# Table loads in 112 and 13 partitions, a later place for two layers, and a last tile by chunks, in an embedding and MLP tower

**Trace summary.** One profiled execution on the slowest core, in us unless ns is written; L12 is line 12 of the kernel. 1 busy time (PEld: TensorE's weight loads), 2 busy tenths in 40 slices (PEclk: granted clock), 3 DMA queues, 4 the chain that ended last, 5 costly groups with the idle time before them and its releaser, 6 DMA issues.

```text
span 432.5 us, 8533 instructions
## 1 busy us (share of the span) xinstructions
PE 381.8 (88%) x3220; PEld 369.0 (85%) x3220; DVE 212.7 (49%) x215; ACT 196.2 (45%) x291; POOL 283.4 (66%) x296
## 2 busy tenths in 40 slices
PE   0077888888999999999999999999999999998867
PEld 0067787878998999899989998999999998998866
DVE  1355858655654555556555646564646553502000
ACT  1123537352745374546454554455454646444211
POOL 4767857777777777777777777777777777710000
PEclk9999999999999999999999999999999999999966
DMA  5544713242424242434243424342333323320200
GB/s 130 165 159 135 209 44 83 70 96 68 102 63 96 69 90 73 89 78 89 72 84 78 83 77 83 79 83 79 74 87 79 82 65 91 72 49 1 40 12 1
DMA packets 70660, 35.48 MB, mean 82 GB/s; under 512 B 56357, under 2 KB 64661, under 8 KB 70642
## 3 DMA queue, kind: packets, MB, share of 16 engines
q0 software_dynamic: 9216, 18.89, 17.2%
q1 hardware_dynamic: 60906, 14.29, 15.4%
q10 hardware_dynamic: 520, 2.05, 1.2%
HBM read 29.22 MB, written 5.98 MB: 81 GB/s over the span
## 4 chain that ended last, share of the span: by engine, by line
PE 82%; DMA 7%; ACT 7%; SPq 2%; issue 1%; DVE 0%; ACTq 0%
PE ps_t L686 32%; PE ps_g L718 23%; PE ps_m L745 9%; PE ps_t L706 6%; DMA featT<-in_tbl_dram 6%; PE ps_m L757 6%; ACT featT L520 3%; PE ps_g L745 2%; ACT featT L512 2%; PE ps_id L669 2%; PE ps_m L766 2%; DMA gram_dram<-gout 1%; PE ps_g L757 1%; SPq L314 1%; SPq L324 1%
## 5 line engine op out<-in xcount | busy, mean ns | idle before, releaser
L385 POOL DMA_INDIRECT emb<-in_tbl_dram,idx x288 | 282.5, 981 | 96.1 <-issue 85.0
L418 DVE TENSOR_TENSOR onehot<-ps_id,row 125x1024 fp32r<-125x1024 f32 (+3 forms) x136 | 153.4, 1187 | 64.4 <-PE ps_id L669 59.9
L686 PE MATMUL ps_t<-onehot,tab_h 125*128 125x256 f32 (+1 forms) x562 | 148.2, 300 | 16.5 <-DVE tab_l L429 12.2
L686 PE MATMUL ps_t<-onehot,tab_l 125*128 125x256 f32 (+1 forms) x562 | 142.7, 290 | 0.0
L686 PEld LDWEIGHTS ps_t<-onehot,tab_h 125*128 125x128 f32 x562 | 112.5, 200 | 18.0 <-issue 16.2
L686 PEld LDWEIGHTS ps_t<-onehot,tab_l 125*128 125x128 f32 x562 | 112.7, 200 | 0.0
L718 PEld LDWEIGHTS ps_g<-featT 128*108 128x108 f32 x1024 | 98.7, 175 | 8.4 <-ACT featT L512 6.1
L718 PE MATMUL ps_g<-featT 128*108 128x108 f32 x1024 | 100.7, 259 | 5.3 <-ACT featT L512 5.1
L512 ACT COPY featT<-ps_t 128x512 f32<-128x512 f32 (+1 forms) x96 | 91.5, 1022 | 9.4 <-PE ps_t L706 9.1
L520 ACT COPY featT<-ps_t 128x256 f32<-128x256 f32 x64 | 38.4, 710 | 97.4 <-PE ps_t L686 97.4
L436 DVE COPY gout<-ps_g 108x864 f32<-108x864 f32 x32 | 33.9, 1058 | 71.8 <-PE ps_g L718 68.7
(11 more groups left out here) (51 smaller groups left out, 190.0 us busy)
## 6 DMA issues: line engine op xcount, KB each, us to landing
gram_dram<-gout SPq DMA_DIRECT2D x64, 91.1 KB
emb<-in_tbl_dram,idx POOLq DMA_INDIRECT x288, 2.6
z_raw<-gram_dram SPq DMA_DIRECT2D x32, 58.5 KB
emb<-in_r_dense_features_dram SPq DMA_DIRECT2D x16, 64.0 KB, 2.0
gout<-in_tbl_dram ACTq DMA_DIRECT2D x2, 500.0 KB
z_raw<-gram_dram SPq DMA_DIRECT2D x16, 52.0 KB
early<-in_W_pairs_dram SPq DMA_DIRECT2D x1, 702.0 KB
featT<-in_tbl_dram SPq DMA_DIRECT2D x1, 625.0 KB
```

The lines of the kernel that those rows point to most:

```text
L385: pool.indirect_dma_start(emb[:, b, k, x, :], None, tables[n - 1][:, :], bass.IndirectOffsetOnAxis(ap=idx[:, b, n - 1:n], axis=0),).then_i ...
L418: nc.vector.tensor_tensor(onehot[:, buffer(x, e), 0:c, 0:w].bitcast(fp32r), numbers, mine, ALU.is_equal).then_inc(s_onehot, 1)
L686: last = nc.tensor.matmul(out, part[:, FIRST[x] + e * c + k, :].bitcast(fp32r), onehot[:, buffer(x, e), k, 0:width(x, i)].bitcast(fp32r), ...
```

**Old kernel.**

- time, median of 3 runs: 434.23 us (434.13 to 434.75)
- the profiled execution: 434.27 us, span 432.5 us
- TensorE matmuls busy: 381.8 us, 88%
- GpSimd busy: 283.4 us, 66%; 288 gathers of 981 ns, and 85.0 us of issue between them
- last gather: begins at 379.34 us, takes 0.94 us
- VectorE, ScalarE busy: 212.7 us, 196.2 us
- DMA from 24 to 28 us: 0.47 of the 16 engines' time, 165 GB/s
- queue of ScalarE, four of the tables: 520 packets, 2.05 MB, 1.2% of 16 engines' span
- 24 products of layer 1 from 385.79 us: 2.95 us

**Computes.**

```
e = stack([tbl_f[ids[:, f]] for f in range(26)], axis=1)     # 2048 x 26 x 128, fp32
c = concat([dense[:, None, :], e], axis=1)                   # 2048 x 27 x 128
inter = einsum('bnd,bmd->bnm', c, c)[:, triu_i, triu_j]      # 351 pairs of each sample
h = concat([dense, inter, dense], axis=1)                    # 2048 x 607
h = relu(h @ W_top1 + b_top1)                                # 512
h = relu(h @ W_top2 + b_top2)                                # 256
y = h @ W_top3                                               # 2048 x 1
```

**Patch.** Each resident table is loaded by two DMAs, of 112 and of 13 partitions, and all of them by SyncE (before, ScalarE issued four of the eight). Layers 2 and 3 of pair 6 move from the middle of pair 7 to behind the last gram. Of the last tile, half of the four stores of the gram are issued by ScalarE, each of the three chunks of `z_raw` has a semaphore of its own, the chunks are split one by one, and TensorE multiplies them as they come, the dense part first; layer 2 follows ReLU by ReLU, and the last two columns of y are copied at once.

```diff
+    LP, SPLIT = 125, 112
-        def load_table(eng, x):
-            eng.dma_start(raw[x], tables[LOOK[x] - 1].rearrange("(p c) d -> p (c d)", c=LC[x])).then_inc(s_table[x], 16)
+            def load_table(x):
+                source = tables[LOOK[x] - 1].rearrange("(p c) d -> p (c d)", c=LC[x])
+                sp.dma_start(raw[x][0:SPLIT], source[0:SPLIT]).then_inc(s_table[x], 16)
+                sp.dma_start(raw[x][SPLIT:LP], source[SPLIT:LP]).then_inc(s_table[x], 16)
...
-            load_table(sp, 4)
-            load_table(sp, 6)
+            for x in range(NA, NL):
+                load_table(x)
             load_idx(0, 1)
             load_dense(0, 1)
-            load_table(sp, 0)
-            load_table(sp, 2)
+            for x in range(NA):
+                load_table(x)
...
-                for j in range(LANES):
-                    sp.dma_start(lanes[j], gout[N * j:N * (j + 1), j]).then_inc(s_scr, 16)
+                last = final(i) and b == 1
+                for j in range(LANES // 2 if last else LANES):
+                    store_lane(sp, b, j)
...
-            split_pairs(PAIRS - 1, 1)
+            for c in range(ZC):
+                dve.wait_ge(s_last_zh, c + 1)
+                nc.vector.tensor_tensor(z_l[0:ZP, c, P:2 * P].bitcast(fp32r), z_raw[:, c, P:2 * P],
+                                        z_h[0:ZP, c, P:2 * P], ALU.subtract).then_inc(s_last_zl, 1)
...
-            for x in (5, 7, 1, 3):
-                load_table(act, x)
...
-                    relu2(i - 1)
                     transposes(1, 4, i)
                     for u in (1, 3):
                         gram(i, 1, u)
-                    take_y(i - 1)
+                    act.wait_ge(s_gram_v, 2 * TILES)
+                    act.wait_ge(s_gram_a, 2 * TILES)
+                    act.wait_ge(s_zld[1], 64 * (PAIRS - 1))
+                    for j in range(LANES // 2, LANES):
+                        store_lane(act, 1, j)
...
             all_pairs(act, pair)
+            relu2(PAIRS - 2)
             last_relu1(0)
-            split_pairs(PAIRS - 1, 1)
+            take_y(PAIRS - 2)
+            for c in range(ZC):
+                act.wait_ge(s_last_z[c], 32 if c == ZC - 1 else 16)
+                nc.scalar.copy(z_h[0:ZP, c, P:2 * P].bitcast(fp32r), z_raw[:, c, P:2 * P]).then_inc(s_last_zh, 1)
             last_relu2(0)
-            last_y(0)
             last_relu1(1)
             last_relu2(1)
-            last_y(1)
+            last_y()
...
                     transposes(1, 3, i)
-                    layer2(i - 1, 0)
-                    layer2(i - 1, 1)
                     transposes(1, 4, i)
-                    layer3(i - 1)
...
+            def last_layer1():
+                for zz in (ZC,) + tuple(range(ZC)):
+                    if zz < ZC:
+                        pe.wait_ge(s_last_zh, zz + 1)
+                        pe.wait_ge(s_last_zl, zz + 1)
+                    rows = P if zz == ZC else ZP
+                    for c in range(HC1):
+                        for k, (w, z) in enumerate(((w1_h, z_h), (w1_l, z_h), (w1_h, z_l))):
+                            last = nc.tensor.matmul(out1(PAIRS - 1, c, 1),
+                                                    w[0:rows, zz, c * P:(c + 1) * P].bitcast(fp32r),
+                                                    z[0:rows, zz, P:2 * P].bitcast(fp32r),
+                                                    start=(zz == ZC and k == 0), stop=(zz == ZC - 1 and k == 2))
+                        if zz == ZC - 1:
+                            last.then_inc(s_last1, 1)
+
+            def last_layer2():
+                for c in range(HC1):
+                    pe.wait_ge(s_last_h1, HC1 + c + 1)
+                    for c2 in range(HC2):
+                        last = nc.tensor.matmul(out2(PAIRS - 1, c2, 1), w2_sb[:, c, c2 * P:(c2 + 1) * P],
+                                                h1[:, c, P:2 * P], start=(c == 0), stop=(c == HC1 - 1))
+                last.then_inc(s_last2, 1)
+
             all_pairs(pe, pair)
-            for b in range(2):
-                if b:
-                    pe.wait_ge(s_gram_v, 2 * TILES)
-                    pe.wait_ge(s_gram_a, 2 * TILES)
-                for c in range(HC1):
-                    layer1(PAIRS - 1, c, b)
-                if not b:
-                    pe.wait_ge(s_gram_v, 2 * TILES)
-                    pe.wait_ge(s_gram_a, 2 * TILES)
-                for c2 in range(HC2):
-                    layer2(PAIRS - 1, c2, b)
-                pe.wait_ge(s_y, PAIRS - 1 + b)
-                layer3(PAIRS - 1, b)
+            for c2 in range(HC2):
+                layer2(PAIRS - 2, c2)
+            for c in range(HC1):
+                layer1(PAIRS - 1, c, 0)
+            layer3(PAIRS - 2)
+            pe.wait_ge(s_gram_v, 2 * TILES)
+            pe.wait_ge(s_gram_a, 2 * TILES)
+            for c2 in range(HC2):
+                layer2(PAIRS - 1, c2, 0)
+            last_layer1()
+            pe.wait_ge(s_y, PAIRS - 1)
+            layer3(PAIRS - 1, 0)
+            last_layer2()
+            layer3(PAIRS - 1, 1)
```

More of the change, by code:

```diff
@@ L47, in dlrm_tower_kernel @@
     HC1, HC2 = H1 // P, H2 // P
-    LP = 125
+    LP, SPLIT = 125, 112
     A, BB = (4, 6, 11, 13), (16, 17, 18, 19)
@@ L163, in dlrm_tower_kernel @@
         s_zld = [sem(f"s_zld{b}") for b in range(2)]
+        s_last_z = [sem(f"s_last_z{c}") for c in range(ZC)]
         s_ident0, s_ident, s_ident16, s_row0, s_row, s_ids16, s_wsum = (
@@ L174, in dlrm_tower_kernel @@
         s_zd_h, s_zd_l, s_zp_h, s_zp_l = sem("s_zd_h"), sem("s_zd_l"), sem("s_zp_h"), sem("s_zp_l")
+        s_last_zh, s_last_zl = sem("s_last_zh"), sem("s_last_zl")
         s_last1, s_last_h1, s_last2, s_last_h2, s_last3 = (
@@ L270, in out1 @@
         def out1(i, c, b=None):
-            if b is not None:
-                bank = ps_g[:, 0, c // 2] if b else ps_t[:, c // 2]
-                return bank[:, c % 2 * P:(c % 2 + 1) * P]
+            if b == 0:
+                return ps_t[:, c // 2, c % 2 * P:(c % 2 + 1) * P]
+            if b == 1:
+                return (ps_t[:, c] if c < 2 else ps_g[:, 0, c - 2])[:, 0:P]
             return ps_m[:, c % 2 * 2 * P:(c % 2 + 1) * 2 * P]
         def out2(i, c, b=None):
-            if b is not None:
-                return ps_g[:, 1, b, c * P:(c + 1) * P]
+            if b == 0:
+                return ps_g[:, 1, 0, c * P:(c + 1) * P]
+            if b == 1:
+                return ps_id[:, 0, 0:P] if c else ps_g[:, 1, 1, 0:P]
             return ps_m[:, c * 2 * P:(c + 1) * 2 * P]
@@ L282, in columns, with store_lane @@
             return slice(0, 2 * P) if b is None else slice(b * P, (b + 1) * P)
-        def load_table(eng, x):
-            eng.dma_start(raw[x], tables[LOOK[x] - 1].rearrange("(p c) d -> p (c d)", c=LC[x])).then_inc(s_table[x], 16)
+        def store_lane(eng, b, j):
+            eng.dma_start(scr[b].rearrange("(n m j g) -> j n m g", n=N, m=N, j=LANES)[j],
+                          gout[N * j:N * (j + 1), j]).then_inc(s_scr, 16)
         @block.sync
@@ L311, in rearrange_gram @@
                     reach(s_zld[b], 64 * i)
-                lanes = scr[b].rearrange("(n m j g) -> j n m g", n=N, m=N, j=LANES)
-                for j in range(LANES):
-                    sp.dma_start(lanes[j], gout[N * j:N * (j + 1), j]).then_inc(s_scr, 16)
+                last = final(i) and b == 1
+                for j in range(LANES // 2 if last else LANES):
+                    store_lane(sp, b, j)
                 reach(s_scr, 64 * (t + 1))
@@ L325, in rearrange_gram @@
                                  cells[n0 * (N + 1):n1 * (N + 1)].rearrange("(n e) s -> n e s", e=N + 1)
-                                 [:, 1:SKEW + 1]).then_inc(s_zld[b], 16)
+                                 [:, 1:SKEW + 1]).then_inc(s_last_z[c] if last else s_zld[b], 16)
                 sp.dma_start(z_raw[ZP - SKEW:ZP, ZC - 1, cols],
-                             cells[SKEW + 1:SKEW * (N + 1):N + 1]).then_inc(s_zld[b], 16)
+                             cells[SKEW + 1:SKEW * (N + 1):N + 1]).then_inc(s_last_z[ZC - 1] if last else s_zld[b], 16)
             load_idx(0, 0)
@@ L363, in _ @@
             rearrange_gram(PAIRS - 1, 1)
-            sp.wait_ge(s_y, PAIRS + 1)
+            sp.wait_ge(s_y, PAIRS)
             sp.dma_start(y.rearrange("(p t) o -> p (t o)", t=TILES), y_sb[:]).then_inc(s_out, 16)
@@ L503, in round_table @@
             def round_table(x):
-                act.wait_ge(s_table[x], 16)
+                act.wait_ge(s_table[x], 32)
                 cs = slice(FIRST[x], FIRST[x] + LC[x])
@@ L566, in last_relu1 @@
                 for c in range(HC1):
-                    if c % 2 == 0:
-                        act.wait_ge(s_last1, 2 * b + c // 2 + 1)
+                    act.wait_ge(s_last1, c + 3 if b else c // 2 + 1)
                     nc.scalar.activation(h1[:, c, columns(b)], out1(PAIRS - 1, c, b), ACT.Relu,
@@ L578, in last_relu2, with last_y @@
```

(5 more changed lines are left out.)

**After the run.** New time over old: 0.954, so faster.

The changed kernel takes 414.4 us (median of 4 runs, 413.12 to 416.27) against 434.49 us for the kernel before: a ratio of 0.954, 95% interval 0.9501 to 0.9578. The forecast was 413.7 us. The profiled execution has a span of 412.5 us, 20.0 us less than before.

A forecast was written before the change was run, and what follows sets the result against it. It took TensorE and the nearly as full GpSimd to bound the loop, and one chain from the last gram through DRAM to the output the tail. 434.2 - 20.5 (11, 2.5 and 7) gave about 413.7 us, range 407 to 421.

The forecast's parts named there:

- The three terms: Front -11 us, before the last gram -2.5 us, tail -7 us.
- The loads of 125 partitions reach few engines: Front: tables get about 4.5 engines' worth; 112 rows should reach all, first gram 15 to 25 us sooner.
- Only part of the front arrives: Front to tile 14: gathers win back 6 to 7 us, plus a slack of about 5; -11 us.
- The moved layers keep the quick pace: Tail, last layer 1: moved layers fill the wait for z; 0.12 us a product in the loop, 0.215 before.
- Split stores save 1.6 us: Tail, the last gram's trip through DRAM: splitting the stores saves 1.6 us.
- Chunks start as they land: Tail, last layer 1: chunks of z start as they land; no size of its own, within the tail's -7 us.
- The way to slower: Loop: TensorE, waiting for gathers in every pair, falls to 0.21 us a product, ending near 445 us; chance of slower 0.02.

**Why the prediction was right, and where two of its terms were not.**

The main cause of the 20 us is twofold: the table loads by 112 and 13 partitions, and the place of layers 2 and 3 of pair 6 behind the last gram. With the new loads and the old tail the kernel took 425.1 us, 9.8 us less than before. With everything new except those two layers it took 420.8 us, so moving them brings the last 6 us or so, down to 414.4. The remaining 4.3 us, from 425.1 to 420.8, are the rest of the new tail. Of that rest, the chunks and the split stores count, if at all, only while the two layers are not moved: taken out with the layers moved, they changed almost nothing (415.6 us). The dense part first, layer 2 taken ReLU by ReLU and the last copy of y at once were not taken out alone.

| step | predicted, us | measured in the spans, us |
|---|---|---|
| first gram | 15 to 25 sooner | 16.2 sooner (59.95 to 43.72) |
| what of it reaches the last transposes of tile 14, first of the last pair | 11 | 10.45 (364.73 to 354.28) |
| from there to the last gram | 2.5 less | 3.30 less (30.96 to 27.66) |
| from the last gram to the end | 7 less | 6.25 less (36.81 to 30.56) |
| sum | 20.5 | 20.0 |

The three terms miss by 0.5 to 0.8 us, two down and one up, so a part of the sum's closeness is luck.

- **The loads of 125 partitions reach few engines: right.** The prediction inferred it from a DMA share of 0.47 and 25 GB/s an engine. The trace of the kernel before shows its terms: the tables' packets of 4 KB took 0.159 us in the median, 25.8 GB/s each, and a gather of 64 KB every 1.25 us is 52 GB/s, so 113 of the 165 GB/s were left to the tables, about 4.5 such packets at a time; exactly five were under way for 22.5 of 38.1 us. That 112 rows would reach all engines no row of that kernel showed; it was the author's guess, and the runs bear it out as far as packets under way tell. With whole tables, all on one queue, the share between 8 and 24 us was 0.47, exactly five packets of the tables were under way for most of the time, the first gram came at 59.16 us and the kernel took 423.8 us; with the split the share was 1.02, fourteen or more packets were under way for 11.4 of 20.4 us and most often sixteen, at 0.248 us a packet, so 25 GB/s an engine did not hold there; the gram came at 43.72 and the time was 414.4 us. Queue and order account for 0.8 us of the first gram as measured, for some 3 us by estimate had the granted clock not been 0.50 in a part of that run's front.
- **Only part of the front arrives: right.** The prediction held that GpSimd's gathers would cap the gain at what they win plus a lead of about 5 us. The last gather began at 373.87 instead of 379.34 us, 5.5 us sooner (6 to 7 were forecast), and the lead, the other 5.0 of the 10.45 us, was used up: TensorE waited 3.8 us in 8 waits for gathers, none before. With 14 of the 288 gathers left out the kernel took 410.0 us, those waits were gone, and the last gram was 17.9 us sooner than before: the front's 14.75 us of that kernel and some 3 us won ahead of the gram.
- **The moved layers keep the quick pace: right.** With the layers back ahead of the gram TensorE paused 1.6 us for z, the granted clock of the rest was 0.50, and 36 products of the last layer 1 took 7.9 us. With the layers moved all 48 of them took 5.31 us at 1.00, against 10.34 us before.
- **Split stores save 1.6 us: wrong.** ScalarE takes 2.47 us to issue its two, where SyncE alone takes 3.26 us for all four, here and in the kernel before (half of that would be the 1.6), and z is no sooner to be loaded. From the end of the last eviction to the first load of z pass 6.17 us before (402.79 to 408.96) and 6.60 us after (390.80 to 397.40); in the changed kernel with all four stores on SyncE it was 6.17 us again. Nothing was saved, and since TensorE was busy all the while, nothing was lost either. The prediction's sum does not hang on this term, since it lets TensorE bound the tail.
- **Chunks start as they land: true and worth nothing here.** With z split at once and all four stores on SyncE the kernel took 415.6 us (415.05 to 415.88 in three executions, 421.56 in one), with an interval that overlaps that of the changed kernel, and the span from the last gram to the end was 30.45 us against 30.56. In the kernel with the layers left ahead of the gram, the rest of the new tail (chunks, stores, the dense part first, layer 2 ReLU by ReLU, one last copy) was worth 4.3 us: 425.1 to 420.8. Which of these brought how much was not separated.
- **Not foreseen: a slower gram.** The last gram took 7.94 us instead of 6.18, after TensorE had been idle for 2.95 us in front of it; between 382 and 390 us the granted clock was 0.79. That is why the tail gave 6.25 us and not 7 or more: in the kernel with whole tables, which has the same tail, the gram took 6.33 us, and from the gram to the end passed 29.0 us instead of 30.56. The pause is ScalarE's, which splits the dense part and z between its last two copies of transposes.
- **The way to slower did not come.** TensorE's waits for gathers in the loop were 1.4 us at most, and the granted clock stayed at 1.00 from 100 to 350 us.

**What to carry to other kernels.**

When loads leave the DMA engines half idle, as here with a share of 0.47, count from the start and the length of the packets how many are under way at once, and try the load in two DMAs of other partition counts: here 112 and 13 in place of 125 brought five packets to sixteen and the share to 1.02. Before counting a faster front in full, look for the engine that is nearly as busy as the one on the chain and find its lead at the end; that lead and what that engine gains itself are the most that can arrive, here 5.0 and 5.5 us. At the tail, look for work that can be put off to where TensorE would wait: here it filled the pause, the granted clock stayed at 1.00, and two measures that shorten the wait itself, chunks and split stores, were then worth nothing.

**What the runs showed that was not expected.**

The clock shows two things. In the first part of the kernel the views put the granted clock at 1.00, yet a product takes 0.21 us, the pace that goes with a recorded 0.50 from 45.0 to 55.3 us of the kernel with whole tables. The 1.00 is no record there: the trace's first record of the clock begins at 31.7 us in the changed kernel, at 49.3 us in the one before and at 38.2 us in the one with whole tables, and in each the quick pace of 0.12 us begins at that moment. So a view's 1.00 ahead of the first record should not be read as the clock.

And pauses of nearly the same length had different ends: after 2.95 us of idle time the gram ran 7.94 us, with a granted clock of 0.79, but in the kernel with whole tables it ran 6.33 us after 2.94 us, at 1.00.

```profile
382.00:390.00 8.00, 8.00 (x66) 7.97 (x67) 2.11 (x2) 0.96 (x2) 0.00 (x0) 0.79 0.00 0
```

What decides between the two was not settled.

Two queues did not bring the four stores of the gram to DRAM sooner than one: 6.60 us from eviction to the next load with two queues, 6.17 us with one.
